# Attention scores: minus the row maxima written into the banks by ScalarE and VectorE, the low part of the queries by two half arrays

## The diff under test

- Row 65 of the second matmul goes. The transposes `turn_max` and ScalarE's copy of the row go as well. SyncE sends the maxima to DRAM and back, repeated on all partitions, into `minus_max` (`place_max` of SyncE).
- Before the matmuls of a step, `minus_max` times 64 is written into its two PSUM banks: for odd steps by ScalarE, for even ones by VectorE. The matmuls then add to what is there (`start=False`).
- The low part of the queries and the high part of the keys are also kept on partitions 64 to 127 (`qlow`, `khigh`, by DMA). The two second matmuls of a step have 64 rows each and lie in the two halves of the array.
- The steps are taken two by two: both first matmuls of two steps (`scores_high`), then both second ones (`scores_low`).
- The pairs for the maxima run two further ahead: in the first block of a head pairs 4 and 5 of the next one, where it was 2 and 3. VectorE's list is rearranged to match.
- A pair takes its 128 queries with a stride of 4, in the order in which the maxima are sent out.

```diff
         qhh = sb("qhh", [P, RING, BT], F16)
         qlm = sb("qlm", [DK + 1, RING, BT], F16)
+        qlow = sb("qlow", [P, RING, BT], F16)
+        khigh = sb("khigh", [P, T], F16)
+        minus_max = sb("minus_max", [P, 2, BT], F16)
         pr = sb("pr", [P, STEPS, 2, BT])
         acc = sb("acc", [P, 2, 2, BT])
...
-        small16 = ps[:, SM, :].bitcast(F16)
+        maxima = nc.dram_tensor("maxima", [1, BT], F16, kind="Internal").ap()
...
+            def double_low(turn, c):
+                sp.wait_ge(ql_ready, turn * HEADS + c + 1)
+                sp.dma_start(qlow[DK:2 * DK, c % RING, :], qlm[0:DK, c % RING, :]).then_inc(low_doubled[c % 2], 16)
             def head(turn, c):
                 if c % 2 == 0 and follow(turn, c) > 1:
                     double_query(turn, c + 2)
                     double_query(turn, c + 3)
+                    double_low(turn, c + 2)
+                    double_low(turn, c + 3)
+                if follow(turn, c):
+                    place_max(turn, c + 1)
                 if c >= GROUP and c % GROUP == 0:
                     share_reciprocals(turn * 2 + c // GROUP - 1)
+            def place_max(turn, c):
+                sp.wait_ge(rowmax_ready, turn * HEADS + c + 1)
+                sp.dma_start(maxima.rearrange("o (p t) -> (o p) t", t=TPB), m16[:, :]).then_inc(max_out, 16)
+                sp.wait_ge(max_out, turn * (16 * HEADS) + 16 * (c + 1))
+                sp.dma_start(minus_max[:, c % 2, :], maxima[0, :].partition_broadcast(P)).then_inc(minus_in[c % 2], 16)
...
             double_query(0, 0)
             double_query(0, 1)
+            double_low(0, 0)
+            double_low(0, 1)
+            for b in range(NB):
+                cols = slice(BT * b, BT * (b + 1))
+                sp.wait_ge(kh_ready, b + 1)
+                sp.dma_start(khigh[DK:2 * DK, cols], khl[0:DK, cols]).then_inc(khigh_in, 16)
+            place_max(0, 0)
             attention(sp, head)
...
-            def place_max(turn, c):
-                act.wait_ge(tr_ready, turn * HEADS + c + 1)
-                nc.scalar.activation(qlm[DK:DK + 1, c % RING, :], small16[DK:DK + 1, 0:BT],
-                                     ACT.Copy).then_inc(t2_ready, 1)
...
+            def place_max(turn, c, j):
+                if j == 1:
+                    act.wait_ge(minus_in[c % 2], turn * (8 * HEADS) + 16 * (c // 2 + 1))
+                if j > 1 or c > 0:
+                    act.wait_ge(p_ready, turn * (HEADS * STEPS) + c * STEPS + j - 1)
+                nc.scalar.activation(ps[:, 2:4, :], minus_max[:, c % 2, :].unsqueeze(1).broadcast_to([P, 2, BT]),
+                                     ACT.Copy, scale=MSPLIT).then_inc(placed, 1)
...
                 group = turn * 2 + c // GROUP - 1
                 exp_step(turn, c, 0)
                 exp_step(turn, c, 1)
+                place_max(turn, c, 3)
                 if c % 2 == 0 and after > 1:
                     save_query(turn, c + 2)
                     save_query(turn, c + 3)
...
                     save_output(turn, c - 1)
                 exp_step(turn, c, 2)
                 exp_step(turn, c, 3)
+                place_max(turn, c, 5)
                 exp_step(turn, c, 4)
                 exp_step(turn, c, 5)
+                place_max(turn, c, 7)
                 if c >= GROUP and c % GROUP == 6:
                     save_outT(group)
                 exp_step(turn, c, 6)
                 exp_step(turn, c, 7)
                 if after:
-                    place_max(turn, c + 1)
+                    place_max(turn, c + 1, 1)
             copy_xnT(3, 0)
             copy_xnT(3, 1)
...
                 dve.wait_ge(mx_free, turn * (HEADS * MPAIRS) + (c + 1) * MPAIRS)
                 if c > 0:
-                    dve.wait_ge(tr_ready, turn * HEADS + c)
+                    dve.wait_ge(max_out, turn * (16 * HEADS) + 16 * c)
                 V.tensor_reduce(m16[:, :], cmax[:, c % 2, :, :], AX.X, ALU.max, negate=True).then_inc(rowmax_ready, 1)
+            def place_max(turn, c, j):
+                if j == 0:
+                    dve.wait_ge(minus_in[c % 2], turn * (8 * HEADS) + 16 * (c // 2 + 1))
+                if j > 0 or c > 0:
+                    dve.wait_ge(p_ready, turn * (HEADS * STEPS) + c * STEPS + j - 1)
+                V.tensor_scalar(ps[:, 0:2, :], minus_max[:, c % 2, :].unsqueeze(1).broadcast_to([P, 2, BT]),
+                                MSPLIT, None, ALU.mult).then_inc(placed_even, 1)
             def low_query(turn, c):
...
                 parity = (c // GROUP - 1) % 2
                 if after == 0:
-                    dve.wait_ge(wo_added, ALL // GROUP - 2)
+                    dve.wait_ge(wo_added, ALL // GROUP - 2 + FREE["wo_added"])
                     for b in range(NB - 1):
                         row_stats(4, b)
                 if after:
-                    pair_max(turn, c + 1, 2)
+                    pair_max(turn, c + 1, 4)
                 if c % 2 == 0 and after > 1:
                     low_query(turn, c + 2)
                     low_query(turn, c + 3)
                 if after:
-                    pair_max(turn, c + 1, 3)
+                    pair_max(turn, c + 1, 5)
+                place_max(turn, c, 2)
                 if c > 0:
                     add_output(turn, c - 1)
                 if after:
-                    pair_max(turn, c + 1, 4)
-                    pair_max(turn, c + 1, 5)
+                    pair_max(turn, c + 1, 6)
+                    pair_max(turn, c + 1, 7)
+                place_max(turn, c, 4)
+                if after:
+                    row_max(turn, c + 1)
                 if c > 0:
                     add_denominators(turn, c - 1)
-                if after:
-                    pair_max(turn, c + 1, 6)
+                if after > 1:
+                    pair_max(turn, c + 2, 0)
                 if c >= GROUP and 2 <= i < 2 + PAIRS:
                     normalise_pair(earlier_group, parity, i - 2)
                 if c >= GROUP and i == GROUP - 1:
                     add_group(earlier_group, parity, turn + (c // GROUP - 1) // 2)
-                if after:
-                    pair_max(turn, c + 1, 7)
-                    row_max(turn, c + 1)
+                if after > 1:
+                    pair_max(turn, c + 2, 1)
+                place_max(turn, c, 6)
                 if c >= GROUP and i == 0:
                     invert(earlier_group)
                 if after > 1:
-                    pair_max(turn, c + 2, 0)
-                    pair_max(turn, c + 2, 1)
+                    pair_max(turn, c + 2, 2)
+                    pair_max(turn, c + 2, 3)
+                if after:
+                    place_max(turn, c + 1, 0)
                 if after == 0:
                     for b in range(NB - 1):
                         normalise(4, b)
...
                     last = mm(ps[:, OB, t * DK:(t + 1) * DK], tile(8 * n + t), wv[:, :], start=True, stop=True)
                 last.then_inc(vp_psum, 1)
-            def scores(turn, c, j):
-                keys = [slice((2 * j + a) * P, (2 * j + a + 1) * P) for a in range(2)]
-                slot = c % RING
+            def key_tiles(j):
+                return [slice((2 * j + a) * P, (2 * j + a + 1) * P) for a in range(2)]
+            def scores_high(turn, c, j):
                 if c == 0 and j % 2 == 0:
                     pe.wait_ge(kl_ready, j // 2 + 1)
                     pe.wait_ge(klm_ones, j // 2 + 2)
                 if c == 0 and j == 1:
                     pe.wait_ge(kl_ready, NB)
-                if j >= 2 or c > 0:
-                    pe.wait_ge(p_ready, turn * (HEADS * STEPS) + c * STEPS + j - 1)
-                for a in range(2):
-                    dst = bank(2 * (j % 2) + a)
-                    mm(dst, khl[:, keys[a]], qhh[:, slot, :], start=True, stop=False)
-                    if j == 0 and a == 0:
-                        pe.wait_ge(ql_ready, turn * HEADS + c + 1)
-                        pe.wait_ge(t2_ready, turn * HEADS + c + 1)
-                    last = mm(dst, kh1[:, keys[a]], qlm[:, slot, :], start=False, stop=True)
-                last.then_inc(st_ready, 1)
+                pe.wait_ge((placed_even, placed)[j % 2], turn * (HEADS * QUADS) + c * QUADS + j // 2 + 1)
+                for a, keys in enumerate(key_tiles(j)):
+                    mm(bank(2 * (j % 2) + a), khl[:, keys], qhh[:, c % RING, :], start=False, stop=False,
+                       skip_group_check=True)
+            def scores_low(turn, c, j):
+                slot = c % RING
+                if j == 0:
+                    pe.wait_ge(ql_ready, turn * HEADS + c + 1)
+                    pe.wait_ge(low_doubled[c % 2], turn * (8 * HEADS) + 16 * (c // 2 + 1))
+                if c == 0:
+                    pe.wait_ge(khigh_in, 16 * NB)
+                keys = key_tiles(j)
+                at = 2 * (j % 2)
+                mm(bank(at), kh1[0:DK, keys[0]], qlm[0:DK, slot, :], start=False, stop=True, skip_group_check=True)
```

(102 more changed lines are left out.)

## The program it belongs to

```python
x = x + _L0_attn_ref(_layernorm(x), ...)      # delta-rule memory
x = x + _L0_ffn_ref(_layernorm(x), ...)       # mixture of 8 experts
x = x + _L1_attn_ref(_layernorm(x), ...)
x = x + _L1_ffn_ref(_layernorm(x), ...)

def _L1_attn_ref(x, Wq, bq, Wk, bk, Wv, bv, Wo, bo):
    D_MODEL, H, DK, DV = (128, 16, 64, 64)
    q = (x @ Wq + bq).reshape(B, S, H, DK)
    k = x @ Wk + bk
    v = x @ Wv + bv
    scores = jnp.einsum('bshd,btd->bhst', q, k) / np.sqrt(DK)
    w = jax.nn.softmax(scores, axis=-1)
    out = jnp.einsum('bhst,btd->bshd', w, v).reshape(B, S, H * DV)
    return out @ Wo + bo
```

## Baseline

| | |
|---|---|
| time, median of 3 | 1769.21 us (1767.87 to 1769.24) |
| the profiled execution, its span | 1772.03 us, 1770.1 us |
| busy in the span: PE, DVE, ACT, POOL | 1663.2, 1115.0, 729.6, 1338.9 us |
| PE busy, first 11 of 40 slices (tenths) | 4 8 9 9 9 8 8 9 9 8 8, then 9 and 8 |
| granted PE clock, the same slices | 8 9 9 9 9 9 7 9 9 9 6, then 9 |
| GpSimd's sums over the steps (L481, L486) | 911.4 + 150.2 + 81.5 us |
| one of them, 128x1024 | 2373 ns |
| exponential of one step (L603) | 512 times, mean 1021 ns |
| copy of a query head (L588) | mean 679 ns |
| GpSimd busy, 600 to 1700 us, all of it attention | 90.64% |

### One profiled run, no edit

One profiled execution on the slowest core, in us unless ns is written; L12 is line 12 of the kernel. 1 busy time (PEld: TensorE's weight loads), 2 busy tenths in 40 slices (PEclk: granted clock), 3 DMA queues, 4 the chain that ended last, 5 costly groups with the idle time before them and its releaser, 6 DMA issues.

```text
span 1770.1 us, 28602 instructions
## 1 busy us (share of the span) xinstructions
PE 1663.2 (94%) x10104; PEld 740.8 (42%) x10104; DVE 1115.0 (63%) x1612; ACT 729.6 (41%) x951; POOL 1338.9 (76%) x698
## 2 busy tenths in 40 slices
PE   4899988998899999999999999999999999999987
PEld 2798875665233333333333333333333333333335
DVE  6993555556566667566655666666567566666661
ACT  4000113334355545454445445444455454454432
POOL 5885223111599999899988998998899899899990
PEclk8999997999699999999999999999999999999999
DMA  2111100000000010010001000100100010010001
GB/s 77 36 24 28 39 21 27 19 27 3 4 4 4 7 28 4 4 28 4 4 5 29 7 4 4 28 4 4 30 4 6 4 28 4 4 28 4 4 1 48
DMA packets 37501, 28.22 MB, mean 16 GB/s; under 512 B 17392, under 2 KB 31984, under 8 KB 37360
## 3 DMA queue, kind: packets, MB, share of 16 engines
q1 hardware_dynamic: 36928, 26.17, 5.9%
q10 hardware_dynamic: 432, 0.21, 0.1%
HBM read 17.85 MB, written 4.33 MB: 13 GB/s over the span
## 4 chain that ended last, share of the span: by engine, by line
PE 74%; DVE 15%; issue 7%; POOL 2%; ACT 1%; DMA 0%; DVEq 0%; SPq 0%; POOLq 0%; ACTq 0%
PE ps L1265 21%; PE ps L1227 11%; PE ps L1231 10%; PE ps L1245 8%; DVE cmax L894 5%; PE ps L1165 3%; PE ps L1119 2%; PE ps L1063 2%; DVE qlm L907 2%; DVE osum L935 2%; PE ps L1281 2%; PE ps L1295 2%; PE ps L1172 1%; PE ps L1273 1%; PE ps L1174 1%
## 5 line engine op out<-in xcount | busy, mean ns | idle before, releaser
L481 POOL TENSOR_TENSOR acc<-acc,pr 128x1024 f32<-128x1024 f32 x384 | 911.4, 2373 | 105.9 <-ACT pr L603 77.5
L894 DVE TENSOR_REDUCE cmax<-ps 128x1 f32<-128x1024 f32 x512 | 626.0, 1223 | 450.8 <-PE ps L1245 448.8
L603 ACT ACTIVATE pr<-ps 128x1024 f32<-128x1024 f32 x512 | 496.8, 1021 | 569.2 <-PE ps L1231 569.2
L1265 PE MATMUL ps<-pr,vt 128*64 128x512 f32 x2048 | 497.0, 605 | 12.5 <-DVE osum L915 12.5
L1227 PE MATMUL ps<-qhh,khl 128*128 128x512 f16 x1024 | 394.2, 385 | 5.7 <-issue 5.2
L1231 PE MATMUL ps<-qlm,kh 65*128 65x512 f16 x1024 | 392.4, 383 | 0.0
L1265 PEld LDWEIGHTS ps<-pr,vt 128*64 128x64 f32 x2048 | 129.7, 136 | 213.0 <-issue 176.4
L1245 PE MATMUL ps<-khh,qhh 64*128 64x512 f16 x1024 | 201.5, 390 | 18.0 <-DVE cmax L894 17.3
L1245 PEld LDWEIGHTS ps<-khh,qhh 64*128 64x128 f16 x1024 | 49.6, 93 | 309.8 <-DVE cmax L894 174.9
L1227 PEld LDWEIGHTS ps<-qhh,khl 128*128 128x128 f16 x1024 | 100.4, 98 | 159.7 <-issue 66.8
L481 POOL TENSOR_TENSOR acc<-pr 128x1024 f32<-128x1024 f32 x64 | 150.2, 2346 | 8.0 <-ACT pr L603 8.0
(11 more groups left out here) (166 smaller groups left out, 1720.3 us busy)
## 6 DMA issues: line engine op xcount, KB each, us to landing
share<-inverses SPq DMA_DIRECT2D x16, 512.0 KB, 6.4
qhh<-qhh SPq DMA_DIRECT2D x64, 64.0 KB, 1.9
scratch<-ukk SPq DMA_DIRECT2D x32, 96.0 KB, 1.9
sub<-scratch SPq DMA_DIRECT2D x64, 48.0 KB, 1.9
ew<-in_ew SPq DMA_DIRECT2D x24, 128.0 KB, 2.2
x<-in_x SPq DMA_DIRECT2D x4, 256.0 KB, 5.4
out<-x SPq DMA_DIRECT2D x4, 256.0 KB, 2.3
wq<-in_wq SPq DMA_DIRECT2D x1, 512.0 KB, 5.0
```

Source lines behind the costliest of these rows:

```text
L481: nc.gpsimd.tensor_tensor(acc[:, c % 2, :, :], first, pr[:, j, :, :], ALU.add).then_inc(pool_acc, 1)
L603: nc.scalar.activation(pr[:, j, :, :], ps[:, 2 * (j % 2):2 * (j % 2) + 2, :], ACT.Exp).then_inc(p_ready, 1)
L894: V.tensor_reduce(cmax[:, c % 2, i // 2, i % 2:i % 2 + 1], ps[:, at:at + 2, :].rearrange("p b c -> p (b c)"), AX.X, ALU.max).then_inc(mx_f ...
L1265: last = mm(ps[DK * a:DK * (a + 1), OB, :], vt[:, t, :], pr[:, t // 2, a, :], start=(t < 2), stop=(t >= KT - 2))
```

## Expected

TensorE was taken to bound the attention, with a serial wait on VectorE's placement added in every block. Blocks, denominators, even heads, normalisation and projections made 29.5 us a head, 9.8 more, 627 over 64: 2396 us; predicted 2400, range 2220 to 2560.

## Measured

Change in run time: +46.7%.

The changed kernel takes 2597.85 us (median of 4, 2590.36 to 2602.42) against 1769.22 us before (1767.87 to 1772.65): 1.467 times as long, 95% interval 1.463 to 1.470. The direction was forecast, but the time lies above the range of 2220 to 2560 us.

The account below looks back on a forecast made before the run.

Parts of the forecast that it names:

- the work that was shed: TensorE's saving per head from shorter score blocks (eight slots) and dropped transposes: 2.1 us.
- The serial chain: Every block: pair start to reduction 0.43 us, reduction 1.23, placement 1.2, handover 0.1; 3.0 us in all, TensorE unable to work meanwhile.
- the small copy's 285 ns: Time of a 128x128 copy into PSUM, from which the placement of 1024 columns was scaled to some 1.2 us.
- The even heads: Two exponentials, ScalarE's placement, two query copies and a low query precede the reduction: about 3.2 us more, 1.6 averaged.
- The gain of the half arrays: Score matmuls: two half-array matmuls of keys and low queries share one slot, a block falling from 1.85 to about 1.4 us.
- The forecast of 29.5 us a head: Attention: 26.6 us for four blocks, 0.4 denominators, 1.6 even heads, 0.9 normalisation and projections; 9.8 us more than before.
- The transfers of the maxima: The maxima's two DMA hops have two blocks to hide in.

## Afterwards

### Why the prediction had the direction right and the time too low

**The main cause** of the 829 us is the order of VectorE's list: in each block the placement into the even banks stands behind the reduction of the maxima pair that TensorE issues immediately ahead of the scores. TensorE then stands still from the end of that pair, through a reduction of 1.23 us and a placement of 1.22 us, until the banks are filled: 2.46 us idle in an ordinary block, 741 us in all 256. With the placements put ahead of these reductions, and so also ahead of the low queries and of the normalisation, the kernel took 1922.62 us in place of 2597.85. That is 675 of the 829 us, with every placement, half array and transfer still in it; the low queries alone are worth 145 of them, as told below. Put by the head, 19.7 us before and 32.8 after: TensorE's idle time grew by 11.3 us and the lower clock cost 4.0 by the estimate below, while the work that was shed gave back 2.2.

**The serial chain.** It was forecast as 3.0 us from pair to scores in every block and a block of 6.65 us; measured in an ordinary block were 2.87 and 6.46 us. That is right for a block at a granted clock of 1.00. The placement was put at 1.2 us and took 1.218, but the way there doesn't hold: eight times the small copy's 285 ns would be 2.3 us, and the step to 1.2 was not worked out. The reduction over as many columns, 1.23 us, would have given it.

**The even heads.** The forecast said that two exponentials, ScalarE's placement, two query copies and a low query stand in the chain there, 3.2 us more. TensorE idled 5.16 us in such a block against 2.46 in another: 2.7 more, a little under the forecast, although both low queries of the even head (1.53 us) stood in the chain and not one. With the low queries moved behind the placement the kernel took 2452.58 us in one run, 145 us less; about 77 of that are the shorter wait, and about 64 the higher clock of the work (0.90 in place of 0.86). The mechanism was right.

**The gain of the half arrays.** The two low matmuls of a step start at the same time (1540.29 us both), and a block of scores takes 1.41 us where eight matmuls took 1.85, as forecast. The gain is real, but cannot show while TensorE stands idle 11.8 us of a head.

**The step that failed: TensorE's own work in the sum of a head was priced at the clock of the kernel before.** The forecast of 29.5 us a head was added up from lengths of matmuls that were read where the granted clock was 0.98 to 1.00. TensorE was busy 19.2 us a head there; less the 2.1 us for what is shed, the sum holds 17.1 us of work and so 12.4 us of idling. Measured were 21.0 us busy, 3.9 more or 250 us over 64 heads, and 11.8 us idle, 0.6 less. Together that is some 210 us, about the distance from 2400 to 2598.

By the trace the clock is the whole of the 3.9 us. In 1600 us of the attention the granted clock, 0.86 on average, was 0.50 for 440 us and 1.00 for the rest, and TensorE was busy for 391 of the 440. As an estimate from these numbers, this work would take half as long at 1.00. That makes 196 us, or 4.0 us a head, the price of the clock, and leaves 17.0 us of work, which is what the forecast had. Single rows show it too: after a wait of 5.16 us four score matmuls took 1.89 us in place of 1.04, and eight value matmuls some 10 us later 3.35 in place of 1.94, at a granted clock of 0.50 in place of 1.00. The forecast's sum of 2396 us has no term for a lower clock, and its range ends at 2560; by the same estimate the clock cost some 257 us.

What lowers the clock here is the gaps in TensorE's work. With eight more matmuls put into the wait of three blocks in four, the kernel took 2496.02 us in one run, 102 us less with 1496 more matmuls, and the clock over the span rose from 0.877 to 0.922. Over the attention the granted clock was 1.00 with TensorE busy 98% of the time (before), 0.96 at 83% (order turned round), 0.92 at 79% (filled) and 0.86 at 64% (the changed kernel). It is not only the long waits: 52 of 148 blocks behind an ordinary wait of about 2.5 us had slow scores as well. With the order turned round TensorE is busy 18.1 us a head at a clock of 0.96; 0.7 us of that is the clock by the same count.

**The transfers of the maxima** were forecast as hidden. In the changed kernel they are: both kinds of placement waited 27 us in all, 4.3 of ScalarE's for the broadcast. With the order turned round they are not: VectorE's placements waited 64.0 us and ScalarE's 85.5 us for a broadcast that is ready 7.6 us after the row maximum. The chain that ended last gives DMA 21% there. From 1000 to 1090 us the two hops are 34% of the chain, 3.0 to 3.7 and 4.3 to 4.7 us each time. This is the likely reason why that kernel still stands some 152 us above the kernel before. It is argued from the trace only, and no run shows what is left without that wait. The open rival is VectorE's fuller list: it is busy 17.0 us a head there (930.54 us of 1200, 54.9 heads), where it was 12.7 before, and TensorE also waited 107.3 us in front of the maxima pairs for its reductions.

### What to carry to other kernels

When an engine that waits in order gets a new duty, look at what stands in front of it in its list and who issued that: a producer's last output, its consumer's work on it, the new duty and the producer's next step form a ring, and its length is added in full (2.46 us of idling in an ordinary block here), though neither engine looks full (here 68% and 55% busy). Place the urgent short duty ahead of the work that can wait, and then look at what that duty itself waits for: here it was the broadcast of the maxima. And where such a ring opens gaps in TensorE's work, price its own matmuls at the clock that the gaps leave, in the central sum: here 0.86 over the attention, where it had been 0.98 to 1.00.

### What the runs showed of the hardware

- Work without use made the kernel faster: 1496 matmuls more, 102 us less, with the granted clock at 0.922 in place of 0.877 over the span.
- TensorE's granted clock of 0.50 in place of 1.00 stood not only behind waits of about 5.2 us (four score matmuls at 1.7 us or more, in place of 1.04, in 24 of 24 blocks): 52 of 148 blocks behind a wait of about 2.5 us had them slow too.
- VectorE's product of two SBUF tensors, 128x512 f32, took 1804 ns on average before and 2259 ns in the changed kernel, though GpSimd was busy only 52% of the span there in place of 76%; with the order turned round it took 1503 ns at 70%. So its length does not follow how busy GpSimd is on average; the cause stays open.
